# Transpose mode, a turned skip term and moved set-up in an attention, scan and expert kernel

## The diff under test

`x_bc` is split: x stays in `x_bc`, B and C go to `bc_tok`, laid out so that one 128-wide transpose takes both of two chunks. The transposes of B and C, of the scaled C, and of the row maxima become instructions in transpose mode. The skip term is now x times D on VectorE, token by token (`x_skip`), and TensorE turns that into `y_ps` ahead of the step's own product. The diagonals of D are not made any more; the rest of `set_up` runs in the fourth pair's attention. The last two steps' exponentials of the last group are added by TensorE, in the PSUM bank in which it makes the sums.

```diff
-SET_IN = (17, 18, 19, 20, 21, 22, 23, 24, 25)
+SET_PAIR, SET_IN = 3, (4, 5, 6, 7, 12, 13, 14, 15, 20)
+BY_TENSOR = 2
@@ add_sums (GpSimd)
-                    if b == 0:
+                    if b == 0 or p * SLOTS + t >= PAIRS * SLOTS - BY_TENSOR:
                         return
@@ body (VectorE, attention)
-                        if not more and sec in SET_IN:
+                        if p == SET_PAIR and sec in SET_IN:
                             set_up(SET_IN.index(sec))
@@ set_up
-                    if part in (5, 6):
-                        d = part - 5
-                        for h in range(M_HEADS):
-                            dve.tensor_scalar(k.skip_diag[:, d, h, :], k.const("ident"), d_skip[:, d, h:h + 1], None,
-                                              ALU.mult).then_inc(s_set, 1)
@@ sum_rows (TensorE)
+                    last = p == PAIRS - 1 and d == UNITS - 1
+                    pe.wait_ge(s_sum, (p * UNITS + d + 1) * (STEPS_U - 1) - (BY_TENSOR if last else 0))
                     for x in range(2):
-                        mm = pe.matmul(ps[head_rows(x), :], ones[:, :], sums[:, d % 2, x, :], start=True, stop=True)
+                        mm = pe.matmul(ps[head_rows(x), :], ones[:, :], sums[:, d % 2, x, :], start=True, stop=not last)
+                    if last:
+                        for t in range(SLOTS - BY_TENSOR, SLOTS):
+                            for x in range(2):
+                                mm = pe.matmul(ps[head_rows(x), :], ones[:, :], prob[:, t % RING, x, :], start=False,
+                                               stop=(t == SLOTS - 1))
@@ max_transposed
-                    for x in range(2):
-                        mm = pe.matmul(ps[head_rows(x), 0:P], row_max[:, x, :], k.const("ident"), start=True, stop=True)
-                    mm.then_inc(s_full, 1)
+                    pe.transpose(ps[:, 0:P], row_max[:, :, :].rearrange("p x c -> p (x c)"), k.const("ident")).then_inc(s_full, 1)
@@ mamba_phase
-        x_bc = sb("x_bc", [P, 2, STEPS, D_CONV])
+        x_bc = sb("x_bc", [P, 2, STEPS, D_INNER])
+        bc_tok = sb("bc_tok", [P, 2, QB_U, 2, 2, D_STATE])
+        x_skip = sb("x_skip", [P, STEPS, D_INNER])
@@ transpose_scaled_c
-                            mm = pe.matmul(ps[:, step_cols(j)], c_tok[:, first_chunk(w, h) + j, :, :].rearrange("p h n -> p (h n)"),
-                                           k.const("ident"), start=True, stop=True)
+                            mm = pe.transpose(ps[:, step_cols(j)], c_tok[:, first_chunk(w, h) + j, :, :].rearrange("p h n -> p (h n)"),
+                                              k.const("ident"))
@@ transpose_bc
-                        for q in range(4):
-                            at = D_INNER + q // 2 * D_STATE
-                            mm = pe.matmul(ps[quarter(q), step_cols(j)], x_bc[:, buf, q % 2 * QB_U + j, at:at + D_STATE],
-                                           k.const("ident"), start=True, stop=True)
+                        mm = pe.transpose(ps[:, step_cols(j)], bc_tok[:, buf, j, :, :, :].rearrange("p b q n -> p (b q n)"),
+                                          k.const("ident"))
@@ own_tokens
+                    if half == 0:
+                        pe.wait_ge(s_skip, w + 1)
+                    for s in range(half * QB_U, (half + 1) * QB_U):
+                        c = chunk(w, s)
+                        pe.matmul(y_ps[half][:, step_cols(c % QB_U)], x_skip[:, c, :], k.const("ident"), is_transpose=True,
+                                  start=(s % QB_U == 0), stop=False, skip_group_check=True)
                     if half == 0:
                         pe.wait_ge(s_xdt, w + 1)
...
-                        for h in range(M_HEADS):
-                            pe.matmul(dst[quarter(h), :], x_bc[:, buf, c, h * HEADDIM:(h + 1) * HEADDIM], skip_diag[:, d, h, :],
-                                      start=(s % QB_U == 0), stop=False, skip_group_check=True)
@@ gates (ScalarE)
-                        act.activation(x_bc[:, buf, cs, :], cols[:, :, 0:D_CONV], ACT.Silu).then_inc(*read(("tok", v, grp)))
+                        act.activation(x_bc[:, buf, cs, :], cols[:, :, 0:D_INNER], ACT.Silu)
+                        j, q = chunks[0] % QB_U, chunks[0] // QB_U
+                        act.activation(bc_tok[:, buf, j:j + len(chunks), :, q, :],
+                                       cols[:, :, D_INNER:D_CONV].rearrange("p c (b n) -> p c b n", b=2),
+                                       ACT.Silu).then_inc(*read(("tok", v, grp)))
@@ vector, mamba_phase
+                def skipped_x(v):
+
+                    d, _, buf = unit(v)
+                    wait(dve, s_y, v * STEPS)
+                    dve.tensor_tensor(x_skip[:, :, :].rearrange("p c (h q) -> p c h q", h=M_HEADS),
+                                      x_bc[:, buf, :, :].rearrange("p c (h q) -> p c h q", h=M_HEADS),
+                                      d_skip[:, d, :].unsqueeze(1).unsqueeze(3).broadcast_to([P, STEPS, M_HEADS, HEADDIM]),
+                                      ALU.mult).then_inc(s_skip, 1)
...
                     if ahead:
                         decayed_x(v)
                         scaled_c(v)
+                        skipped_x(v)
                     if finished_at(w) is not None:
                         add_output(finished_at(w))
```

More of the change, by code:

```diff
@@ L193, in setup_phase @@
     k.a_neg = keep("a_neg", [P, 2, M_HEADS])
-    k.skip_diag = keep("skip_diag", [P, 2, M_HEADS, P])
     k.strict = keep("strict", [P, 2, P], F32R)
@@ L743, in set_up @@
                     out_proj = k.weight("out_proj").rearrange("p (d c) -> p d c", d=2)
-                    d_skip = k.weight("d_skip").rearrange("p (d h) -> p d h", d=2)
                     norm_w = k.weight("norm_w")
@@ L968, in sum_rows @@
                     ps = take(p, at, ("sum", d))
-                    pe.wait_ge(s_sum, (p * UNITS + d + 1) * (STEPS_U - 1))
+                    last = p == PAIRS - 1 and d == UNITS - 1
+                    pe.wait_ge(s_sum, (p * UNITS + d + 1) * (STEPS_U - 1) - (BY_TENSOR if last else 0))
                     for x in range(2):
-                        mm = pe.matmul(ps[head_rows(x), :], ones[:, :], sums[:, d % 2, x, :], start=True, stop=True)
+                        mm = pe.matmul(ps[head_rows(x), :], ones[:, :], sums[:, d % 2, x, :], start=True, stop=not last)
[4 more added lines that the diff above has]
+                                               stop=(t == SLOTS - 1))
                     mm.then_inc(s_full, 1)
@@ L1144, in mamba_phase @@
         w_z, w_tok, w_out, bias_parts, a_neg = k.w_z, k.w_tok, k.w_out, k.bias_parts, k.a_neg
-        skip_diag, eps, strict, taps = k.skip_diag, k.eps, k.strict, k.taps
+        eps, strict, taps = k.eps, k.strict, k.taps
+        d_skip = k.weight("d_skip").rearrange("p (d h) -> p d h", d=2)
+        x_skip = sb("x_skip", [P, STEPS, D_INNER])
         ones = sb("ones", [P, P], BF16)
@@ L1211, in mamba_phase @@
         s_etok = sem("m_etok")
+        s_skip = sem("m_skip")
         s_x = sem("m_x")
@@ L1391, in updates @@
                         for h in range(M_HEADS):
-                            mm = pe.matmul(upd[quarter(h), s % QB_U, quarter(h)], x_bc[:, buf, c, D_INNER:D_INNER + D_STATE],
+                            mm = pe.matmul(upd[quarter(h), s % QB_U, quarter(h)], bc_tok[:, buf, c % QB_U, 0, c // QB_U, :],
                                            x_w[:, buf, c, h, :], start=True, stop=True, skip_group_check=True)
@@ L1645, in scaled_c @@
                         dve.tensor_tensor(c_tok[:, cs, :, :],
-                                          x_bc[:, buf, cs, D_INNER + D_STATE:D_CONV].unsqueeze(2).broadcast_to(whole),
+                                          bc_tok[:, buf, :, 1, first_chunk(v, h) // QB_U, :].unsqueeze(2).broadcast_to(whole),
                                           decay[:, buf, 1, cs, :].unsqueeze(3).broadcast_to(whole), ALU.mult).then_inc(s_ctok, 1)
+                def skipped_x(v):
[5 more added lines that the diff above has]
+                                      ALU.mult).then_inc(s_skip, 1)
                 def decayed_x(v):
@@ L1716, in _ @@
                 scaled_c(0)
+                skipped_x(0)
                 for w in range(ALL_UNITS):
```

## The program it belongs to

```python
# attention: each softmax row is a max, exponentials, their sum, and a product with the values
wts = jnp.einsum('bechw,becij->behwij', qx, kx) * scale
wts = jax.nn.softmax(wts, axis=-1)
...
# scan of one direction
z, xbc, dt = jnp.split(zxbcdt, [D_INNER, D_INNER + CONV_DIM], axis=-1)
xbc = jax.nn.silu(conv)
xh, Bm, Cm = jnp.split(xbc, [D_INNER, D_INNER + D_STATE], axis=-1)
xh = xh.reshape(b, l, NHEADS, HEADDIM)
dt = jax.nn.softplus(dt + dt_bias)
y = _ssd(xh, dt, A, Bm, Cm) + xh * D[None, None, :, None]     # the skip term is xh * D
yg = y.reshape(b, l, D_INNER) * jax.nn.silu(z)
yn = yg * jax.lax.rsqrt(jnp.mean(yg * yg, -1, keepdims=True) + EPS) * norm_w
return yn @ out_proj
```

## Baseline

| | |
|---|---|
| median of 3 runs | 2457.36 us |
| profiled execution, its own time | 2456.89 us |
| its span in the trace | 2455.1 us |
| TensorE busy | 2354.7 us (96%) |
| GpSimd busy | 1764.6 us (72%) |
| VectorE busy | 1625.1 us (66%) |
| ScalarE busy | 1303.6 us (53%) |
| attention, scans, experts | about 0 to 1466, 1466 to 2290, 2290 to 2455 us of the span |

### One profiled run, no edit

How to read it: one execution, slowest core, us unless ns; L and a number is a source line. 1 busy time by engine, 2 the same in 40 slices (tenths; PEclk the granted TensorE clock), 3 DMA queues, 4 the chain that set the end, 5 groups by cost and what they waited for, 6 DMA issues and landing times. The chain is left out here.

```text
span 2455.1 us, 50560 instructions
## 1 busy us (share of the span) xinstructions
PE 2354.7 (96%) x20804; PEld 1382.5 (56%) x20804; DVE 1625.1 (66%) x2106; ACT 1303.6 (53%) x2046; POOL 1764.6 (72%) x1101
## 2 busy tenths in 40 slices
PE   6999999999999999999999889999999999999798
PEld 3545545545445444454445437778777787777432
DVE  5776666666666666666766835767667676676677
ACT  3545555555555555455555445666666666666321
POOL 3777777777777777777777758778787787877332
PEclk9999999999999999999999989999999999999899
DMA  4000000000000000000000000000000000000011
GB/s 115 1 9 1 1 9 1 1 10 1 1 10 1 10 1 1 9 1 1 9 1 1 1 15 2 10 2 11 10 2 11 2 10 11 2 11 2 10 35 35
DMA packets 7509, 23.21 MB, mean 9 GB/s; under 512 B 1520, under 2 KB 1520, under 8 KB 7280
## 3 DMA queue, kind: packets, MB, share of 16 engines
q1 hardware_dynamic: 6992, 18.66, 3.2%
q10 hardware_dynamic: 288, 1.32, 0.2%
HBM read 11.58 MB, written 4.19 MB: 6 GB/s over the span
## 5 line engine op out<-in xcount | busy, mean ns | idle before, releaser
L479 POOL TENSOR_TENSOR sums<-sums,prob 128x1024 f32<-128x1024 f32 x384 | 922.6, 2403 | 266.9 <-ACT prob L508 235.5
L636 DVE TENSOR_REDUCE half_max<-rows 128x2 f32<-128x1024 f32 x508 | 621.8, 1224 | 354.3 <-PE rows L924 352.7
L508 ACT ACTIVATE prob<-scores 128x1024 f32<-128x1024 f32 x512 | 497.6, 1024 | 410.6 <-PE scores L948 403.6
L963 PE MATMUL o_acc<-prob,v_keys 128*64 128x512 f32 x2048 | 487.4, 597 | 0.0
L1763 POOL TENSOR_TENSOR da_mask<-consts,da_high 128x512 fp32r<-128x512 f32 x256 | 287.8, 1124 | 190.7 <-DVE da_low L1627 132.5
L1763 POOL TENSOR_TENSOR da_mask<-consts,da_low 128x512 fp32r<-128x512 f32 x256 | 308.8, 1206 | 0.0
L963 PEld LDWEIGHTS o_acc<-prob,v_keys 128*64 128x64 f32 x2048 | 142.3, 137 | 256.5 <-issue 230.7
L924 PE MATMUL rows<-k_hi,q_hi 64*128 64x512 f32 x1016 | 232.8, 454 | 25.2 <-DVE half_max L636 25.1
L924 PEld LDWEIGHTS rows<-k_hi,q_hi 64*128 64x128 f32 x1016 | 95.4, 184 | 218.7 <-issue 151.6
L479 POOL TENSOR_TENSOR sums<-prob 128x1024 f32<-128x1024 f32 x64 | 151.5, 2367 | 88.4 <-ACT prob L508 88.3
L1317 PE MATMUL bank<-w_tok,taps 128*128 128x196 f32 x1024 | 205.0, 339 | 0.0
(11 more groups left out here) (248 smaller groups left out, 3623.0 us busy)
## 6 DMA issues: line engine op xcount, KB each, us to landing
taps<-taps SPq DMA_DIRECT2D x16, 256.0 KB, 2.9
out_dram<-X SPq DMA_DIRECT2D x32, 128.0 KB, 2.4
X<-in_x_dram SPq DMA_DIRECT2D x6, 512.0 KB, 10.1
h_cond<-in_L_conv_q_cond_dram SPq DMA_DIRECT2D x16, 128.0 KB, 2.9
X<-in_x_dram SPq DMA_DIRECT2D x4, 256.0 KB, 4.4
h_cond<-in_L_conv_k_a_cond_dram SPq DMA_DIRECT2D x8, 128.0 KB, 2.8
h_cond<-in_L_conv_k_b_cond_dram SPq DMA_DIRECT2D x8, 128.0 KB, 3.0
mamba_weights<-in_w_mamba_dram SPq DMA_DIRECT2D x1, 977.0 KB, 16.1
```

Of the source, the lines that this page charges most:

```text
L479: pool.tensor_tensor(sums[:, u % 2, :, :], so_far, prob[:, t % RING, :, :], ALU.add).then_inc(s_sum, 1)
L508: act.activation(prob[:, t % RING, :, :], scores[t % 2][:, :, :], ACT.Exp, scale=float(C) ** -0.5).then_inc(s_exp, 1)
L636: dve.tensor_reduce(half_max[:, u % 2, :, i // 2, i % 2], rows_at(p, r)[:, :, :], AX_X, ALU.max).then_inc(s_rows_free, 1)
L963: mm = pe.matmul(o_acc[head_rows(x), :], v_keys[:, 1 - m, b, h * C:(h + 1) * C], prob[:, t % RING, x, :], start=(b == 0), stop=(b == STEPS ...
```

## Forecast, written ahead of the run

TensorE was taken to set the pace in the scans and to be full in attention. The sum was 2457 - 80 (scans) - 13 (row maxima) - 8 (set-up and sums) = 2356 us; predicted 2358 us, range 2315 to 2410.

## Measured

The kernel needs nearly the same time, 0.19% more.

| | before | after |
|---|---|---|
| median | 2455.72 us (20 runs) | 2460.59 us (20 runs) |
| ratio to before | 1 | 1.0019, 95% interval 1.0013 to 1.0025 |
| profiled execution, its span | 2456.89, 2455.1 us | 2458.76, 2456.8 us |
| TensorE / GpSimd busy | 2354.7 / 1764.6 us | 2315.2 / 1773.8 us |
| VectorE / ScalarE busy | 1625.1 / 1303.6 us | 1683.5 / 1309.7 us |

The kernel became slower by 0.2%, where a gain of some 4% was forecast. One of the 20 runs of the kernel before took 2662.66 us, in a slower state of the chip, and is left out of the ratio. TensorE is busy 39 us less and the end does not move: the scans take 840.9 us instead of 835.9, attention gives back 3.9 us, the experts stay. By the mark used here the scans of the kernel before end at 2302.6 us, not at about 2290.

What follows compares the result with a forecast made beforehand.

Steps and rivals of the forecast that it cites:

- 80 us less in the scans: Scans: TensorE 3.8 us per unit shorter, at most 122 us over 32 units; 2.5 us per unit taken as gain.
- the 32 skip products: Scans, TensorE: removing the skip products saves 97.3 us / 30 = 3.24 us per unit.
- VectorE's product: Scans: an added 128x1024 product, 1.5 us per unit like x_w; with the output, some 2 us more up to da_low.
- One transpose at 0.12 us in transpose mode: Scans, TensorE: one instruction of 0.12 us instead of about 0.25 us; twenty per unit make 2.5 us.
- The ring without these transposes: Scans: GpSimd's half-unit masks, their TensorE product, next projection, ScalarE and VectorE up to da_low; 21 to 23 us against 25.
- Transposing the row maxima: Attention, TensorE: the maximum's transpose goes from 0.41 us to one instruction, 64 times; about 13 us saved.
- Moving the set-up: Attention's last pair: TensorE loses 5.5 us beside VectorE's set-up; with two sums, moving returns about 9 us, less 1 or 2.
- TensorE adding two steps' probabilities: End of attention: TensorE idles 11 us, 5 on GpSimd's sums; taking two sums over and moving the set-up returns about 9 us.
- The forecast's other side: Scans: transpose mode keeps both instructions; TensorE's saving of about 1.3 us per unit is lost to later da_low; about 2450 us.

## Afterwards

### Why the prediction was wrong

The forecast was 2358 us (its own sum gives 2356): 80 us less in the scans, 2.5 per unit, 13 from the transposes of row maxima and 8 from the set-up and the sums. The kernel took 2460.6 us.

The main cause: TensorE stopped setting the pace of the scans as soon as its work got shorter. Its stream shrank by 2.1 us per unit, and only 0.35 us per unit came out, even in pairs at full clock (99.6 us for four units against 101.0). The rest turned into waits, 49 us in a stretch of 750 where there had been 8: for GpSimd's masks (8.1), for VectorE's g and weights (26.7), for ScalarE's reads of PSUM banks behind VectorE's step sizes (14.2). Leaving out TensorE's turning of the skip term, 19 us of its busy time, changed the kernel by -0.1%, with 17 us more at half clock. Halving GpSimd's mask work, with TensorE's unchanged, brought it from 2460.6 to 2420.1 us: some 22 us from shorter pairs (96.9 us) and some 17 from a clock that stayed up. Even then TensorE waited 39 us of 750, some 5 per pair, for VectorE and ScalarE; what these waits hang on was not taken apart. The second cause is the clock, which took some 13 us in the scans and 5 in the fourth pair of attention; without these 18 us the changed kernel would stand at about 2442 us, an estimate, still only 0.5% below the kernel before. Point by point:

- The forecast priced the 32 skip products at 3.24 us per unit, the group's busy time divided by 30. This is the term that was mis-sized on TensorE. Groups of two kinds alternated every 0.22 us and each was recorded with 0.40, so the overlap counted twice. From start to start, turning the skip term in one piece saved 0.6 us per unit, where the forecast took 3.24 less 1.0. With the skip term back on TensorE and the other transposes left in transpose mode the kernel was faster, 2446.3 us, and its scans 11.5 us shorter. That is the clock and not the work: it was at half for 10.2 us of the stretch instead of 34.0, and pairs at full clock took 99.7 us, the same as with the turn. What TensorE saves by the turn, VectorE's product takes back.
- One transpose at 0.12 us in transpose mode was right: eight on the scaled C took 0.96 us from start to start instead of 1.90, four on B and C 0.49 instead of 1.01. With the skip term: 2.1 us per unit in place of 3.8. The Trainium skill, page "TensorE: Matmul & The Clock Gate", section "Terms", calls the mode 4x faster for FP32. This kernel's stream shows 2x, weight load included, and the measurement decides here.
- The ring without these transposes was put at 21 to 23 us. It runs from GpSimd's masks of half a unit over their product on TensorE and the next projection to the step sizes, the last of which (da_low) releases the next masks. That step failed. In an undisturbed unit of the kernel after, da_low released the masks at 2107.0 us, and the next unit's da_low at 2132.1: 25.1 us. The masks took 8.0, the projection 7.6 and the rest up to da_low 4.9, all as forecast. But the masks were ready at 2115.0 and TensorE came to their product at 2117.5, since its own order (output products, the second half's steps, states) lies in the ring too, and four steps of product took 2.1 us, not 0.7. In part TensorE was late because the unit's other masks, spread by VectorE's traffic from 8 to 10.9 us, had kept it waiting 1.3 us, up to 2106.2. So the 2.5 us of gain per unit were not to be had from TensorE's transposes alone.
- VectorE's product was counted as 1.5 us and a delay of da_low. It took 1.85 us, and leaving it out brought only 4 us (2456.2 us; 8.4 in the scans of the profiled execution), a small part of what is missing.
- The clock was not in the forecast. The granted clock fell to 0.50 for some 6 us in four pairs of the traced execution, each time after TensorE had waited, and those pairs took 102.2 to 103.2 us instead of 99.6: some 13 us. With plain products in place of transpose mode it stayed at 1.00 from 1500 to 2250 us, but the longer stream made that kernel 2467.6 us. On the page "TensorE: Matmul & The Clock Gate", section "Part 4: PE-mode transpose", the Trainium skill says that transpose mode does not count as TensorE being busy in the way that products do. The two runs agree with that, but they differ in TensorE's waits as well: none over 0.8 us against one of 1.8 ahead of each drop. With half the masks all transposes were in that mode, the waits of six whole pairs were at most 1.5 us, and the clock did not fall in them. So the mode alone does not bring the drops; a kernel with the waits and without the mode was not tried.
- Transposing the row maxima was to bring 13 us at 0.41 us for each transpose. Same misreading: 0.31 us from start to start before, 0.26 after. The marks drift by 0.04 us per transpose, 2.5 us in all.
- Moving the set-up was to give back most of 5.5 us, for 1 or 2 us in the fourth pair. There it cost 13 us. TensorE had been busy 99% of that pair, and VectorE's row maxima, which it needs, stood behind the set-up's instructions, two of them copies of one row that took up to 2.4 us beside GpSimd's sums: TensorE's waits for them grew from 1.8 to 10.0 us. The other 5 us are the clock, at half for 10.2 us there; the kernel with the skip term back on TensorE had no drop there and lost 8.2 us. The last pair regained 8.5 us. With the set-up back in the last pair, and all else changed, the kernel took 2451.3 us, a ratio of 0.9982 to the kernel before.
- TensorE adding two steps' probabilities did what was forecast: its 5 us of waiting for the sums went, for 1.9 us of products.

The forecast's other side (about 2450 us, were both instructions kept) did not happen, as transpose mode is one instruction; that the time came out near it is chance.

### What to carry to other kernels

Price work on a pipelined engine from start to start in the timeline, not by a group's busy time over its count: where short groups alternate, both count the overlap. An engine that is busy 99% of a stretch bounds it only until the next ring, so add up that ring with everything in it that the shortened engine itself still does. Work moved ahead of time must land where no full engine waits for what stands behind it in its engine's order. And compare the granted clock of two runs before their difference is put down to an engine: here two kernels whose pairs at full clock agree within 0.1 us differ by 11.5 us in the scans.

### What the runs showed of the hardware

- A product on VectorE that reads SBUF twice and one on GpSimd hold each other up: VectorE's c_tok product took 1523 ns beside all masks and 684 ns beside half of them, and single masks took 1.48 or 2.02 us beside VectorE's products instead of 1.04. The Trainium skill's page "SBUF — State Buffer", section "SBUF: two separate sides", describes the shared pair of ports as an exclusive lock for a whole instruction, not a split of bandwidth. The trace agrees so far as lengths can show it: the slowed masks are mostly 0.4 or 1.0 us longer, as if held up until VectorE's instruction ended.
- One row copied by VectorE in the fourth pair (1x392, bf16) took 2.42 and 2.28 us, and the cast beside it 0.36.
- A wait of nearly 2 us was followed by 6 us at half the granted clock in some pairs and not in others, in the same place of the same kernel; the kernel with plain products in place of transpose mode did not have it from 1500 to 2250 us, nor did the one with half of GpSimd's masks in six pairs, where no such wait stood.
